# Five engine lists reordered in a causal attention kernel gated by a feed-forward network

### Which function is being tuned?

```python
def reference(x, W_K, W_Q, W_V, W_O, W1, b1, W2, b2):      # x: 4 x 1024 x 128, 16 heads of 64
    xn = layernorm(x)
    k, q, v = (einsum('ihd,bpd->biph', W, xn) for W in (W_K, W_Q, W_V))
    scores = einsum('biph,biqh->biqp', k, q)
    attn = softmax((tril(scores) - 1e10 * (1 - tril(ones))) / sqrt(64))
    z = einsum('biph,biqp->biqh', v, attn)
    s = einsum('df,bqf->bqd', W_O, flat(z))
    h = relu(xn @ W1 + b1)                                   # 128 -> 512
    g = silu(h @ W2 + b2)
    return x + s * g
```

### Which lines change?

The instructions and their data stay; the order in all five lists changes. Near the start, TensorE takes K.0.1 ahead of B.0.0, and ScalarE splits the second chunk of weights (WS.1) after its first copies and no longer before them; ScalarE's X.0 and VectorE's NB.0 stand later. In the middle, scores and projections are interleaved in another way, L.2 to L.5 stand earlier, and Z.0, Z.1 and Z.3 stand at other places of GpSimd's list. Near the end, L.4 and L.5 come ahead of PV.5, S.6.5 comes behind PV.5, O.0 to O.5 all come ahead of PV.6, where O.2 to O.5 came behind PV.7, V.3.3 comes behind L.6, G.0 to G.2 come earlier in VectorE's list, and GpSimd takes Z.5 ahead of A.7.1.

```diff
@@ -44,46 +44,47 @@
 WARM_UP = 4
 ORDER = {
     "pe": [
-        "D.0 D.1 X.0 D.2 D.4 F.6 F.0 X.1 D.3 K.0.0 Q.0 W1.2 W1.3 V.0.1 B.0.0 B.0.1 V.0.3 W1.1 V.1.1 B.0.2 B.0.3 K.0.1",
-        "W1.0 V.0.2 B.0.4 B.0.5 Q.2 K.1.0 Q.1 K.1.1 K.2.1 K.2.0 V.0.0 W2 B.1.0 S.0.0 S.0.1 S.0.2 B.1.1 PV.0.0 S.0.3 B.1.2",
-        "B.1.3 PV.0.1 PV.0.2 B.1.4 S.0.4 B.1.5 V.1.0 V.1.2 B.2.0 S.0.5 B.2.1 PV.0.3 PV.0.4 PV.0.5 B.2.2 B.2.3 S.1.0 V.1.3",
-        "L.0 B.2.4 S.1.1 S.1.2 S.1.3 S.1.4 S.1.5 B.2.5 K.3.0 Q.3 K.3.1 K.4.0 Q.4 PV.1.0 B.3.0 B.3.1 B.3.2 PV.1.1 PV.1.2",
-        "PV.1.3 PV.1.4 B.3.3 S.2.0 S.2.1 S.2.2 B.3.4 PV.1.5 S.2.3 B.3.5 S.2.4 S.2.5 L.1 B.4.0 B.4.1 V.2.1 K.5.0 K.4.1 Q.5",
-        "B.4.2 B.4.3 PV.2.0 PV.2.1 PV.2.2 PV.2.3 B.4.4 S.3.0 S.3.1 S.3.2 B.4.5 PV.2.4 PV.2.5 S.3.3 B.5.0 S.3.4 S.3.5",
-        "B.5.1 V.2.3 K.5.1 B.5.2 B.5.3 PV.3.0 PV.3.1 PV.3.2 PV.3.3 PV.3.4 PV.3.5 B.5.4 B.5.5 S.4.0 K.6.1 K.6.0 Q.6 V.3.2",
-        "L.2 B.6.0 S.4.1 S.4.2 S.4.3 S.4.4 B.6.1 S.4.5 L.3 B.6.2 B.6.3 K.7.1 V.3.1 V.3.3 K.7.0 Q.7 V.2.2 V.2.0 V.3.0",
-        "B.6.4 S.5.0 S.5.1 S.5.2 B.6.5 PV.4.0 L.4 S.5.3 B.7.0 S.5.4 S.5.5 B.7.1 PV.4.1 PV.4.2 PV.4.3 B.7.2 S.6.0 S.6.1",
-        "S.6.2 B.7.3 PV.4.4 PV.4.5 B.7.4 S.6.3 S.6.4 B.7.5 S.6.5 PV.5.0 PV.5.1 PV.5.2 PV.5.3 PV.5.4 PV.5.5 S.7.0 S.7.1",
-        "S.7.2 S.7.3 S.7.4 S.7.5 L.5 L.6 O.0 O.1 PV.6.0 PV.6.1 PV.6.2 PV.6.3 PV.6.4 PV.6.5 LS.0 LS.1 LS.2 LS.3 PV.7.0",
-        "PV.7.1 PV.7.2 PV.7.3 PV.7.4 PV.7.5 O.2 O.3 O.4 O.5 O.6 LO.0 LO.1",
+        "D.0 D.1 X.0 D.2 X.1 D.3 D.4 K.0.0 K.0.1 Q.0 W1.0 V.0.1 B.0.0 B.0.1 W1.2 Q.1 V.0.2 V.0.0 F.0 B.0.2 B.0.3 K.1.1",
+        "W1.1 V.1.0 F.6 B.0.4 B.0.5 K.2.1 W1.3 Q.2 K.1.0 V.1.2 W2 B.1.0 S.0.0 B.1.1 S.0.1 S.0.2 S.0.3 B.1.2 PV.0.0 B.1.3",
+        "B.1.4 K.2.0 V.1.3 K.3.0 V.0.3 B.1.5 S.0.4 S.0.5 B.2.0 B.2.1 PV.0.1 PV.0.2 PV.0.3 B.2.2 S.1.0 S.1.1 S.1.2 B.2.3",
+        "PV.0.4 PV.0.5 B.2.4 S.1.3 S.1.4 B.2.5 Q.3 V.1.1 K.3.1 L.0 B.3.0 S.1.5 B.3.1 PV.1.0 PV.1.1 PV.1.2 PV.1.3 B.3.2",
+        "S.2.0 S.2.1 S.2.2 B.3.3 PV.1.4 PV.1.5 B.3.4 S.2.3 S.2.4 S.2.5 B.3.5 K.4.1 Q.4 K.5.1 K.5.0 K.4.0 V.2.0 V.2.3 Q.5",
+        "V.2.2 L.1 B.4.0 B.4.1 PV.2.0 PV.2.1 B.4.2 S.3.0 S.3.1 S.3.2 B.4.3 PV.2.2 B.4.4 S.3.3 S.3.4 B.4.5 B.5.0 PV.2.3",
+        "L.2 PV.2.4 PV.2.5 B.5.1 B.5.2 B.5.3 PV.3.0 PV.3.1 PV.3.2 B.5.4 S.3.5 S.4.0 B.5.5 Q.6 K.6.0 K.6.1 V.2.1 S.4.1",
+        "S.4.2 S.4.3 S.4.4 B.6.0 B.6.1 PV.3.3 PV.3.4 PV.3.5 B.6.2 S.4.5 S.5.0 S.5.1 S.5.2 B.6.3 PV.4.0 L.3 B.6.4 B.6.5",
+        "K.7.1 V.3.0 Q.7 V.3.1 K.7.0 V.3.2 S.5.3 B.7.0 S.5.4 S.5.5 B.7.1 PV.4.1 PV.4.2 PV.4.3 B.7.2 S.6.0 S.6.1 S.6.2",
+        "B.7.3 PV.4.4 PV.4.5 B.7.4 S.6.3 S.6.4 B.7.5 L.4 L.5 PV.5.0 PV.5.1 PV.5.2 PV.5.3 PV.5.4 PV.5.5 S.6.5 S.7.0 S.7.1",
+        "S.7.2 S.7.3 S.7.4 S.7.5 L.6 V.3.3 O.0 O.1 O.2 O.3 O.4 O.5 PV.6.0 PV.6.1 PV.6.2 PV.6.3 PV.6.4 LS.0 PV.6.5 LS.1",
+        "LS.2 PV.7.0 PV.7.1 LS.3 PV.7.2 PV.7.3 PV.7.4 PV.7.5 O.6 LO.0 LO.1",
     ],
     "act": [
-        "DV.0 NN.0 DV.1 X.0 NN.1 W1S X.1 WS.0 WS.1 K.0.0 Q.0 W1.2 W1.3 V.0.1 V.0.3 W1.1 V.1.1 EX K.0.1 W1.0 V.0.2 Q.2",
...
-        "S.5.2 C.4 S.5.3 S.5.4 S.5.5 T.6 S.6.0 S.6.1 S.6.2 S.6.3 E.4 S.6.4 S.6.5 T.7 S.7.0 S.7.1 S.7.2 E.5 S.7.3 S.7.4",
-        "C.5 S.7.5 C.6 E.6",
+        "DV.0 NN.0 DV.1 NN.1 X.0 W1S X.1 WS.0 K.0.0 K.0.1 Q.0 W1.0 V.0.1 WS.1 W1.2 Q.1 V.0.2 V.0.0 K.1.1 W1.1 V.1.0 EX",
+        "K.2.1 W1.3 Q.2 K.1.0 T.0 V.1.2 W2 S.0.0 S.0.1 S.0.2 S.0.3 K.2.0 V.1.3 K.3.0 V.0.3 S.0.4 S.0.5 T.1 S.1.0 S.1.1",
...
+        "K.5.0 K.5.1 V.2.0 K.4.0 Q.5 V.2.3 V.2.2 C.1 T.3 S.3.0 S.3.1 S.3.2 S.3.3 S.3.4 C.2 E.2 T.4 S.3.5 S.4.0 Q.6 K.6.0",
+        "K.6.1 V.2.1 S.4.1 S.4.2 S.4.3 S.4.4 T.5 S.4.5 E.3 S.5.0 S.5.1 S.5.2 C.3 V.3.0 K.7.1 Q.7 V.3.1 K.7.0 V.3.2 S.5.3",
+        "S.5.4 S.5.5 T.6 S.6.0 S.6.1 S.6.2 S.6.3 E.4 S.6.4 C.4 T.7 C.5 S.6.5 S.7.0 S.7.1 S.7.2 E.5 S.7.3 S.7.4 C.6 S.7.5",
+        "V.3.3 E.6",
     ],
     "dve": [
-        "MO.0 MO.1 VA.0 NA.0 MO.2 NB.0 MO.3 VA.1 NA.1 NB.1 X.0 X.1 K.0.0 Q.0 B.0.0 W1S B.0.1 B.0.2 B.0.3 K.0.1 B.0.4",
...
-        "M.5.0 M.5.1 B.6.5 M.5.2 B.7.0 M.5.3 T.6 RR.3 B.7.1 B.7.2 M.5.4 M.5.5 M.6.0 B.7.3 M.6.1 M.6.2 B.7.4 B.7.5 M.6.3",
-        "M.6.4 M.6.5 T.7 M.7.0 M.7.1 RR.4 M.7.2 RR.5 M.7.3 M.7.4 M.7.5 G.1 RR.6 RL.0 G.2 RL.1 LZ.0 LZ.1 LP LO.0 LO.1",
+        "MO.0 MO.1 VA.0 NA.0 MO.2 MO.3 VA.1 NB.0 NA.1 NB.1 X.0 X.1 K.0.0 K.0.1 Q.0 B.0.0 B.0.1 Q.1 B.0.2 B.0.3 K.1.1 W1S",
+        "B.0.4 B.0.5 K.2.1 T.0 K.1.0 Q.2 B.1.0 B.1.1 M.0.0 B.1.2 B.1.3 M.0.1 B.1.4 K.2.0 M.0.2 K.3.0 B.1.5 T.1 B.2.0",
...
+        "T.5 K.6.0 M.4.0 Q.6 K.6.1 M.4.1 RR.1 M.4.2 B.6.0 M.4.3 B.6.1 B.6.2 M.4.4 M.4.5 RR.2 B.6.3 M.5.0 B.6.4 M.5.1",
+        "B.6.5 K.7.1 M.5.2 RR.3 Q.7 K.7.0 T.6 B.7.0 M.5.3 M.5.4 M.5.5 B.7.1 B.7.2 M.6.0 B.7.3 M.6.1 M.6.2 B.7.4 B.7.5 T.7",
+        "G.0 M.6.3 M.6.4 RR.4 G.1 M.6.5 RR.5 G.2 M.7.0 RR.6 M.7.1 M.7.2 M.7.3 M.7.4 RL.0 M.7.5 RL.1 LP LZ.0 LZ.1 LO.0",
+        "LO.1",
     ],
     "pool": [
-        "WS.1 HS.2.0 HS.3.1 W2S HS.1.2 HS.0.3 A.0.1 A.0.2 A.0.3 A.0.4 A.0.5 A.1.1 A.1.2 A.1.3 A.1.4 A.1.5 A.2.1 A.2.2 A.2.3 A.2.4 Z.0 A.2.5 A.3.1 A.3.2",
-        "A.3.3 A.3.4 A.3.5 A.4.1 A.4.2 A.4.3 A.4.4 Z.1 A.4.5 A.5.1 A.5.2 A.5.3 Z.2 A.5.4 A.5.5 A.6.1 A.6.2 A.6.3 Z.3",
-        "A.6.4 A.6.5 A.7.1 A.7.2 A.7.3 Z.4 Z.5 Z.6 LQ",
+        "WS.1 HS.0.0 HS.2.1 W2S HS.1.2 HS.3.3 A.0.1 A.0.2 A.0.3 A.0.4 A.0.5 A.1.1 A.1.2 A.1.3 A.1.4 A.1.5 A.2.1 A.2.2",
+        "A.2.3 A.2.4 A.2.5 A.3.1 A.3.2 A.3.3 A.3.4 A.3.5 A.4.1 A.4.2 A.4.3 A.4.4 Z.0 Z.1 A.4.5 A.5.1 A.5.2 Z.2 A.5.3",
+        "A.5.4 Z.3 A.5.5 A.6.1 A.6.2 A.6.3 A.6.4 A.6.5 Z.4 Z.5 A.7.1 A.7.2 A.7.3 Z.6 LQ",
     ],
     "sp": [
-        "TT.0 TT.1 RA.0 TT.2 TT.3 RB.0 RC.0 RA.1 RB.1 RC.1 TT.4 RA.2 TT.5 RB.2 RC.2 RA.3 RB.3 RC.3 TT.6 TT.7 RA.4 RB.4",
-        "RC.4 RA.5 RB.5 RA.6 RC.5 RB.6 RC.6",
+        "TT.0 TT.1 RA.0 TT.2 RA.1 TT.3 RB.0 RC.0 TT.4 RB.1 RA.2 RC.1 TT.5 RA.3 RB.2 RC.2 RB.3 RC.3 TT.6 RA.4 RB.4 RA.5",
+        "RC.4 TT.7 RB.5 RC.5 RA.6 RB.6 RC.6",
     ],
 }
```

### What did one profiled run look like?

One profiled execution on the slowest core, in us unless ns is written; L12 is line 12 of the kernel. 1 busy time (PEld: TensorE's weight loads), 2 busy tenths in 40 slices (PEclk: granted clock), 3 DMA queues, 4 the chain that ended last, 5 costly groups with the idle time before them and its releaser, 6 DMA issues.

```text
span 150.3 us, 3255 instructions; the slowest of 8 cores (149.4 to 150.3 us)
## 1 busy us (share of the span) xinstructions
PE 143.6 (96%) x1170; PEld 103.3 (69%) x1170; DVE 105.2 (70%) x282; ACT 96.9 (64%) x189; POOL 100.0 (67%) x99
## 2 busy tenths in 40 slices
PE   6799999999999999999999999999999999999990
PEld 4576778756778846875786677699558769457650
DVE  1763898569997699579889887676667832068822
ACT  3389679881898891868677468898697668511000
POOL 7259994019761967005967996599998999896223
PEclk9999999999999999999999999999999999999999
DMA  5599100000000000000020200001004000112201
GB/s 136 168 305 293 50 4 2 19 0 0 7 1 18 4 0 19 2 0 4 20 70 9 77 12 1 7 14 58 23 1 88 4 0 20 53 26 71 72 0 70
DMA packets 6523, 6.49 MB, mean 43 GB/s; under 512 B 3020, under 2 KB 4588, under 8 KB 6508
## 3 DMA queue, kind: packets, MB, share of 16 engines
q1 hardware_dynamic: 6076, 5.90, 13.6%
q10 hardware_dynamic: 432, 0.39, 0.8%
HBM read 5.41 MB, written 0.29 MB: 38 GB/s over the span
## 4 chain that ended last, share of the span: by engine, by line
PE 87%; DMA 5%; SPq 2%; DVE 1%; issue 1%; POOL 1%; ACT 1%; POOLq 1%; DVEq 0%
PE z_ps L674 20%; PE pair L650 20%; PE pair L633 9%; PE pair L660 6%; DMA early<-wqkv 5%; PE pair L528 4%; PE pair L696 4%; PE pair L533 3%; PE pair L537 3%; PE pair L597 3%; PE pair L684 3%; PE pair L598 2%; PE pair L599 2%; PE pair L674 2%; POOL xq_sb L508 1%
## 5 line engine op out<-in xcount | busy, mean ns | idle before, releaser
L482 POOL TENSOR_TENSOR acc<-acc,prob 128x768 f32<-128x768 f32 (+5 forms) x44 | 52.2, 1186 | 9.0 <-DVE prob L964 4.9
L819 ACT ACTIVATE prob<-pair 128x896 f32<-128x896 f32 (+4 forms) x48 | 36.8, 813 | 18.1 <-PE pair L660 17.8
L674 PE MATMUL z_ps<-prob,vals 128*64 128x256 f32 (+7 forms) x240 | 32.0, 405 | 0.0
L674 PEld LDWEIGHTS z_ps<-prob,vals 128*64 128x64 f32 x240 | 15.4, 136 | 14.6 <-issue 10.5
L939 DVE CUSTOM_DVE_ANT_0 pair<-pair,consts_sb,part_max 128x256 f32<-128x256 f32 (+1 forms) x32 | 18.4, 623 | 6.1 <-PE pair L633 6.1
L946 DVE TENSOR_REDUCE part_max<-pair 128x2 f32<-128x1024 f32 x16 | 19.4, 1223 | 4.4 <-PE pair L633 4.4
L738 ACT ACTIVATE less_max<-turned 4x128 fp32r<-4x128 f32 x64 | 19.6, 307 | 2.6 <-DVE turned L1009 1.7
L964 DVE SCALAR_TENSOR_TENSOR prob<-prob,seen_ps 128x128 f32<-128x128 f32 (+1 forms) x56 | 15.0, 296 | 9.0 <-ACT prob L819 9.0
L650 PE MATMUL pair<-q_hi,k_hi 64*128 64x448 f32 (+7 forms) x128 | 21.1, 315 | 0.0
L650 PE MATMUL pair<-q_hi,k_lo 64*128 64x448 f32 (+7 forms) x128 | 20.9, 311 | 0.0
L650 PE MATMUL pair<-q_lo,k_hi 64*128 64x448 f32 (+7 forms) x128 | 20.8, 311 | 0.0
(11 more groups left out here) (120 smaller groups left out, 257.6 us busy)
## 6 DMA issues: line engine op xcount, KB each, us to landing
tokens<-recip_rows SPq DMA_DIRECT2D x14, 128.0 KB, 3.2
early<-wqkv SPq DMA_DIRECT2D x3, 384.0 KB, 8.7
wo_sb<-wo SPq DMA_DIRECT2D x1, 512.0 KB, 8.6
less_max<-less_max SPq DMA_DIRECT2D x8, 51.0 KB
tokens<-x SPq DMA_DIRECT2D x2, 128.0 KB, 3.9
tokens<-x ACTq DMA_DIRECT2D x2, 128.0 KB, 4.1
early<-w SPq DMA_DIRECT2D x1, 256.0 KB, 6.2
early<-wqkv SPq DMA_DIRECT2D x1, 256.0 KB, 6.4
```

The costliest lines, as they stand in the source:

```text
L482: nc.gpsimd.tensor_tensor(a[:, :, q0:OWN], a[:, :, q0:OWN], prob[:, slot % RING, :, col:col + queries_of(j)], ALU.add)\
L674: last = mm(bank[lo_half(h), q0 % bank_queries(p):q0 % bank_queries(p) + q1 - q0], vals[(p // 2) % 2][:, j, (p % 2) * P + h * DH:(p % 2) * ...
L819: nc.scalar.activation(prob[:, slot % RING, :, 0:width], pair_of(e)[:, :, 0:width], ACT.Exp)\
```

### What were the times without the change?

| | |
|---|---|
| time, median of 3 runs | 152.2 us (152.02 to 152.29) |
| profiled execution, its own time | 152.3 us |
| span of its slowest core | 150.3 us (cores 149.4 to 150.3) |
| granted TensorE clock | 1.0 of full speed on all cores |
| TensorE busy | 143.6 us (96%), 1170 matmuls |
| VectorE busy | 105.2 us (70%) |
| GpSimd busy | 100.0 us (67%) |
| ScalarE busy | 96.9 us (64%) |

### What was predicted before the run?

TensorE was taken to bound the kernel, so only waits on its path count. Start 0.15 us won, end 0.4 won, L.5 0.2 lost: about 0.4 us won, so 151.8 us, range 150.7 to 153.2.

### What happened to the run time?

The edit cost 1.8% of the run time.

The changed kernel was slower: 155.12 and 155.64 us where no core ran long below the full clock, against 152.21 us before, ratio 1.0184 [1.0133, 1.0235], 2.8 us; the interval leaves open whether it is more or less than 2%. The other four of its six executions took 171.4 to 172.0 us, with two to six of the eight cores at a mean granted clock of 0.83; the ratio leaves them out.

The account below looks back on a forecast made before the run.

Parts of the forecast that it names:

- TensorE bounds the kernel and only its path counts: Whole kernel: 87% of the chain ending last, about 131 of 150.3 us, is TensorE's pieces; only waits there count.
- The start wins 0 to 0.3 us: Start of lists: ScalarE's key copy starts sooner, but tokens come later and one more projection precedes the first coarse product.
- Tokens: Start of lists: the new list puts the normalised tokens later; counted within the start's 0 to 0.3 us won.
- The end wins 0.4 us: End: with O.0 to O.5 ahead of PV.6, the last addition hangs on LO.0 alone; 0.4 us won.
- L.5 costs 0.2 us: Middle: L.5 must follow GpSimd's A.5.5, delayed by one more Z; half of a 0.4 us TensorE stall, 0.2 us lost.
- The strongest way to a slower time: GpSimd falls behind through earlier Z's and holds L.5, O.5 and LS.0, some 1.2 us in all: 153.4 us.
- The rest of the middle is zero, give or take 1 us: Middle of the lists, apart from the L.5 term: no net gain or loss, give or take 1 us.

### Why was the prediction wrong?

The prediction was 151.8 us (150.7 to 153.2), a gain of 0.4 us; the kernel took 155.1 to 155.6 us at full clock, 2.8 us more than before (ratio 1.0184 [1.0133, 1.0235]).

The step that failed is the sum's first term, the start of the lists, counted as 0 to 0.3 us won: it costs 1.7 to 1.8 us, and that is the main cause. With the lists of the kernel before up to W2 (the feed-forward network's second product) and the changed ones behind it, the kernel took 153.23 us, 1.0 us over the kernel before beside it (ratio 1.0066 [1.0042, 1.0090]). So putting the start back wins about 1.8 of 2.8 us.

The changed kernel's own trace says the same. On its five cores at full clock W2 starts at 26.9 us (median), 1.0 us later than before (25.9 us), and with one projection (0.7 us) less done: 1.7 us, as much as the median spans differ by (151.6 against 149.9 us). The first projection (K.0.0) starts 0.2 us later, although about 0.6 us of filler no longer stands ahead of it. So some 0.8 us is lost ahead of it and 0.9 us between it and W2; both are estimates from the rows of one execution.

The two halves don't add up piece by piece. From W2 to LO (the last product with W_O) the changed kernel takes 120.3 us where it was 119.3 us, and 0.7 us of that is the projection; with the start put back it takes as long without that projection. The stall at W2 thus hides most of what the later lists cost, probably because the other engines get ahead meanwhile.

- **TensorE bounds the kernel and only its path counts.** Right, and the loss is found there: TensorE stood still 1.6 us ahead of W2, a wait that wasn't there before.

- **The start wins 0 to 0.3 us.** This step failed. It followed ScalarE's split of the second weight chunk (WS.1) only to the first coarse product, and that did come sooner (13.29 against 14.16 us on core 3). It didn't ask who else waits for the split. GpSimd's list begins with WS.1's lower half, and its splits of W2 and of the hidden rows run behind it without a gap: the chain began at 14.80 instead of 12.31 us and ended at 26.27 instead of 23.78 us. It had 2.35 us to spare before, and W2 was also put behind one projection less. With the filler products back, setting WS.1 back as well took the time from 155.76 to 154.60 us and the wait from 1.6 to 0.9 us. The rest of the wait is the later place of W1.3, the last product of the hidden rows: GpSimd's last split then waited 1.21 us for its copy. With the filler and the order of the tokens put back, setting W2 behind two more projections took the wait to 0.3 us and the time from 154.19 to 153.56 us.

- **Tokens.** The prediction named their later place and gave it no price of its own; it is the largest single part that was put back. VectorE's NB.0 behind MO.3 and VA.1, and ScalarE's X.0 behind NN.1, make the first transposes wait until all four parts of the tokens have landed, which differs from core to core: the waits for tokens were 0.3 to 2.0 us on the eight cores, where three of eight had waited 0.2 to 0.9 us. With the filler back, setting this order back too took 155.76 to 154.19 us (ratios 1.0216 and 1.0087, each to the kernel before measured beside it).

- **One core stood for eight.** The sum was made on one core, but the time is the slowest one's. In the two executions of the changed kernel at full clock the slowest core was 1.55 us behind the median core on average, and in the kernel before 0.6 to 1.1 us. The spells at half clock happen in both: in 3 of 40 executions the kernel before had a core at 0.989 too. In the profiled execution core 0 stood still 1.44 us before its first transposes, then 0.35 us, and then got half clock (0.50, the 1.2 GHz level) from 10 to 13 us; it ended at 154.2 us where core 3 ended at 151.2 us. Timeline and windows of core 0 after:

```profile
8.21 0.71 PE L565 MATMUL pair<-ident,tokens 128*128 128x128 f32 x4 [1.44 <-DVE tokens L885]
...
9.81 0.89 PE L565 MATMUL pair<-ident,tokens 128*128 128x128 f32 x3 [0.35 <-DVE tokens L885]
```

```profile
6.00:10.00 4.00, 2.21 (x11) 1.27 (x10) 3.40 (x16) 2.77 (x8) 1.14 (x2) 0.98 0.92 215
10.00:13.00 3.00, 3.00 (x9) 2.52 (x9) 1.38 (x2) 1.62 (x3) 2.33 (x2) 0.50 1.02 319
13.00:14.00 1.00, 1.00 (x5) 0.81 (x4) 0.00 (x0) 0.41 (x1) 0.21 (x1) 0.86 0.97 302
```

TensorE was busy for 2.21 of 4 us (first column after the length) ahead of the fall to 0.50 (third from the right). The Trainium skill, page "TensorE: Matmul & The Clock Gate", Part 1, says that the array's clock falls to 1.2 GHz after idling and comes back with activity; this trace agrees, with 0.50 behind the idle stretch and the rise during 13 to 14 us.

- **Filler.** The prediction didn't weigh the move of D.4, F.0 and F.6 at all. It goes with the executions of 171 us. In the kernel before with that move alone, all eight cores ran at a mean clock of 0.825 to 0.828 in each of four executions and it took 171.81 us; the kernel before had no such core in 40 executions. Altogether, cores near 0.83 came in 11 of 14 executions of the three kernels with the filler moved (the changed kernel: four of six), and in 2 of 36 of the six other kernels, which had it in its old place. The low clock began behind a stretch in which TensorE was busy for 3.94 of 4 us, so it isn't the fall from idling, and before the moved F pieces ran. Why the filler's place decides is open: its D pieces work on zeros and its F pieces on tokens, and that wasn't taken apart. The Trainium skill, same page and part, tells of a peak-current limiter at 13/16 of the clock for dense matmuls on three cores of a die; the level agrees with the 0.81 of the windows, but the kernel before keeps all eight cores dense at 1.0, and here the measurement decides.

- **The end wins 0.4 us.** A little large: with O.0 to O.5 ahead of PV.6 the last addition no longer waits for the gated sum but for LO.0, and from the start of LO to the end it is 4.5 us instead of 4.8 us on core 3, 0.3 us won (0.2 us in the medians of the cores). The step that the chain of the gated sum "has long run" by then is wrong: VectorE took its product only at 145.26 us, behind the reciprocal of the last pair, and the sum was ready just 0.57 us before it was needed.

- **L.5 costs 0.2 us.** The stall feared, behind GpSimd's extra products Z, is not there. GpSimd ended the additions that L.5 needs at 116.15 + 1.27 = 117.42 us, and L.4 and L.5 began at 118.07 us, behind a wait of 0.31 us of the weight load for ScalarE's exponential. Core 3 after:

```profile
116.15 1.27 POOL L483 TENSOR_TENSOR acc<-acc,prob 128x256 f32<-128x256 f32 x2
...
118.07 0.59 PEld L685 LDWEIGHTS pair<-acc,ones 128*32 128x32 f32 x16 [0.31 <-ACT prob L820]
118.07 1.07 PE L685 MATMUL pair<-acc,ones 128*32 128x256 f32 x16
```

- **The strongest way to a slower time.** It was a pile-up on GpSimd at the end, and did not come about; O.5 and LS.0 show no wait either. GpSimd did hold TensorE, but at W2.

- **The rest of the middle is zero, give or take 1 us.** With the start put back it came out a little beyond the bad edge: the changed lists behind W2 cost 1.0 us net of the shorter end, so the middle alone costs about 1.3 us (1.0 + 0.3, an estimate). In the changed kernel itself only about 0.3 us of it shows (120.3 - 119.3 - 0.7). The rows point at products that stand too near the masks and exponentials they use: weight loads of PV waited 1.9 us for masked probabilities where they had waited 0.9 us, and those of L 1.6 us for exponentials where it was 0.8 us, on core 3 and with the start as before. No run changed those places one by one, so that is argued and not shown.

### What carries over to other kernels?

When a piece moves in one engine's list, follow every engine that waits for it, not only the nearest use: here a split of 0.85 us, put 2.5 us later on ScalarE (11.36 to 13.89 us on core 3), moved a chain of 11 us on GpSimd and used up a slack of 2.35 us. A list without slack at the start is paid by the slowest core: it turns each core's own landing time, and the clock's answer to a wait of a microsecond, into time. Filler products have an effect on the granted clock that is worth a run of its own, by every core's clock over several executions, before they are moved: the changed kernel took 171 us or more in four of six executions, which weighs more than the 2.8 us. And what two halves of a change cost can't be added up when the wait in the first gives the engines of the second time to get ahead.

### What did the runs show of the hardware?

- A wait of 1.15 us in the middle of dense work was followed by half clock on one to three of the eight cores in each of three executions (mean clock 0.987 to 0.989), and core 0 of the profiled one lost 2.5 us by it (153.2 us, against 150.7 us on core 3); core 2 of that execution, at 0.988, took 153.0 us, and the other six kept a clock of 0.998 or more and took 150.7 to 151.9 us.
- The place of three filler pieces, near 8 us or later, went with whether the cores ran nearly all of the kernel at 0.81 of the clock: 171.8 against 152.3 us.
- The low clock doesn't take a whole die: in the profiled execution of the changed kernel cores 4 and 5 had 0.826 and 0.827, and cores 6 and 7 had 0.998 and 1.000.
